# Mixing a spectrum's modes with 128-row weights instead of pairs of 64-row weights

**Profile.** One profiled execution on the slowest core, in us unless ns is written; L12 is line 12 of the kernel. 1 busy time (PEld: TensorE's weight loads), 2 busy tenths in 40 slices (PEclk: granted clock), 3 DMA queues, 4 the chain that ended last, 5 costly groups with the idle time before them and its releaser, 6 DMA issues.

```text
span 2911.9 us, 65904 instructions
## 1 busy us (share of the span) xinstructions
PE 2561.6 (88%) x23485; PEld 1969.7 (68%) x23741; DVE 1745.9 (60%) x5018; ACT 1372.1 (47%) x2757; POOL 1165.0 (40%) x1069
## 2 busy tenths in 40 slices
PE   7999999999999997559249999999999999999987
PEld 5565756575657434323138888888888888888987
DVE  3433343334333534565779877778787878877843
ACT  0422142214221421234237677666676666776764
POOL 2100010001000000000276777777777777777774
PEclk6999799979997996569569999999999999999998
DMA  2100010001000000000511112111111111121111
GB/s 89 66 0 0 2 66 0 0 2 66 0 0 2 1 0 5 2 0 1 169 50 45 50 50 51 51 50 50 50 51 50 51 51 49 49 52 50 51 50 37
DMA packets 45736, 106.20 MB, mean 36 GB/s; under 512 B 23041, under 2 KB 23361, under 8 KB 44673
## 3 DMA queue, kind: packets, MB, share of 16 engines
q0 software_dynamic: 33792, 69.27, 9.2%
q1 hardware_dynamic: 11633, 32.67, 3.3%
HBM read 101.34 MB, written 0.53 MB: 35 GB/s over the span
## 4 chain that ended last, share of the span: by engine, by line
PE 34%; POOL 7%; issue 5%; DVE 5%; ACT 0%; DMA 0%; SPq 0%; DVEq 0%; POOLq 0%; ACTq 0%; another core or an unknown queue 0%
PE me_bank L1811 13%; PE me_bank L1797 10%; POOL me_got L2128 7%; PE me_bank L1787 3%; PE me_bank L1802 1%; PE me_bank L1860 1%; PE me_bank L1963 1%; PE me_bank L1896 1%; PE me_bank L1833 1%; PE me_bank L1746 1%; PE me_bank L1871 1%; DVE me_places L1711 1%; DVE me_places L1710 1%; PE me_bank L1883 0%; PE me_bank L1847 0%
## 5 line engine op out<-in xcount | busy, mean ns | idle before, releaser
L2128 POOL DMA_INDIRECT me_got<-in_table,me_rows x1024 | 1078.0, 1053 | 325.8 <-issue 311.9
L1811 PE MATMUL me_bank<-me_tab,me_wt 128*128 128x128 f32 x4096 | 587.4, 288 | 16.0 <-ACT me_wt L1823 12.6
L1811 PEld LDWEIGHTS me_bank<-me_tab,me_wt 128*128 128x128 f32 x4096 | 511.4, 196 | 54.9 <-issue 34.5
L1797 PE MATMUL me_bank<-me_split,me_spread 128*128 128x128 bf16 x6144 | 436.7, 222 | 51.0 <-issue 37.9
L1797 PEld LDWEIGHTS me_bank<-me_split,me_spread 128*128 128x128 bf16 x6144 | 395.4, 99 | 69.2 <-issue 4.1
L1823 ACT ACTIVATE me_wt<-me_bank 128x512 f32<-128x512 f32 x512 | 305.7, 597 | 288.1 <-remote 155.2
L1817 ACT ACTIVATE me_penalty<-me_bank,me_threshold 128x512 bf16<-128x512 f32 x512 | 348.6, 681 | 84.9 <-PE me_bank L1787 82.3
L398 POOL TENSOR_SCALAR mixw<-mixw,const 128x4608 f32<-128x4608 f32 x4 | 48.2, 12054 | 627.2 <-DMA mixw<-in_mixw 627.2
L598 PE MATMUL bank<-relu,head_now 128*128 128x512 f32 x512 | 273.2, 626 | 0.0
L606 PEld LDWEIGHTS bank<-const,relu 128*128 128x128 f32 x1536 | 201.7, 192 | 91.8 <-issue 91.8
L1323 POOL MEMSET sa_ones<- 128x1 f32 x1 | 0.1, 99 | 576.7 <-POOLq L1183 576.7
(11 more groups left out here) (323 smaller groups left out, 3889.7 us busy)
## 6 DMA issues: line engine op xcount, KB each, us to landing
mixw<-in_mixw SPq DMA_DIRECT2D x4, 4608.0 KB, 13.7
me_got<-in_table,me_rows POOLq DMA_INDIRECT x1024
me_got<-in_spread SPq DMA_DIRECT2D x1, 2048.0 KB, 7.5
xin<-in_xin SPq DMA_DIRECT2D x1, 896.0 KB
const<-in_const SPq DMA_DIRECT2D x1, 578.5 KB
me_got<-in_table,me_rows_cls POOLq DMA_INDIRECT x32, 2.6
out_h<-h SPq DMA_DIRECT2D x1, 512.0 KB, 4.4
tok_const<-in_tok_const SPq DMA_DIRECT2D x1, 194.0 KB, 2.3
```

What stands on the lines that cost most here:

```text
L1797: pe.matmul(bank[DS[n % 2]][:, 128 * i:128 * i + 128], spread[:, 4 * (n % BATCHES) + i, :], split[k][:, tokens(n)], start=(i == 0 and k == ...
L1811: ins = pe.matmul(o, wt[:, n % 2, 128 * i:128 * i + 128], tab[:, d, 4 * b + i, :], start=(b == 0 and i == 0), stop=(b == BATCHES - 1 and i ...
L2128: pool.indirect_dma_start(got[:, hd, j, :], None, io["table"], bass.IndirectOffsetOnAxis(rows[:, side, hd, j:j + 1], 0)).then_inc(gathered ...
```

**Starting point.**

| | before |
|---|---|
| time, median of 3 runs | 2921.27 us (2914.54 to 2923.36) |
| profiled execution's own time | 2913.7 us |
| its span | 2911.9 us |
| TensorE busy (PE) | 2561.6 us, 88% |
| TensorE weight load (PEld), overlaps PE | 1969.7 us, 68% |
| VectorE busy (DVE) | 1745.9 us, 60% |
| ScalarE busy (ACT) | 1372.1 us, 47% |
| GpSimd busy (POOL) | 1165.0 us, 40% |

**Reference program.**

```python
def fourier_layer(x, fw_i):
    Bm, C, M, N = x.shape
    x_ft = jnp.fft.rfft2(x, s=(M, N), norm='ortho')
    w_lo = fw_i[0, ..., 0] + 1j * fw_i[0, ..., 1]
    w_hi = fw_i[1, ..., 0] + 1j * fw_i[1, ..., 1]
    lo = jnp.einsum('bixy,ioxy->boxy', x_ft[:, :, :M1, :M2], w_lo)
    hi = jnp.einsum('bixy,ioxy->boxy', x_ft[:, :, -M1:, :M2], w_hi)
    out_ft = jnp.zeros(x_ft.shape, dtype=x_ft.dtype)
    out_ft = out_ft.at[:, :, :M1, :M2].set(lo)
    out_ft = out_ft.at[:, :, -M1:, :M2].set(hi)
    return jnp.fft.irfft2(out_ft, s=(M, N), norm='ortho')
...
for i in range(L):
    x1 = fourier_layer(h, fw[i])
    x1 = jax.nn.relu(conv1x1(x1, w1_w[i], w1_b[i]))
    x1 = conv1x1(x1, w2_w[i], w2_b[i])
    h = h + x1
```

**Change tried.** A mode's matmul now takes both halves as one weight of 128 rows. For this the spectrum is laid apart in `apart` (a view of `g2`): for each mode 64 columns, the first 32 with the upper half's rows and zeros below, the other 32 with the lower half's rows and zeros above. Six blocks of 24 columns groups fit in the buffer; a slot is used again when its block is mixed. ScalarE copies the upper rows, GpSimd the lower rows, and GpSimd clears the buffer once a layer. The ring takes 12 mixing items of 128 rows instead of 24 of 64. The order of blocks in the tail is changed to match. The small weights are made by VectorE during the mixing, `head_now` in four parts. Far from this, in the table lookup, `split_low` does its small copy to `inv_z` ahead of a subtraction, and one semaphore serves for both.

```diff
-PLAN_MIX, PLAN_TURN = 2 * BLOCKS, 2 * PAIRS
+PLAN_MIX, PLAN_TURN = BLOCKS, 2 * PAIRS
+SLOTS = BLOCKS // 2
+XB = BM // 2
...
-        g2 = sb("mixed_w1", [128, MODES * B])
+        g2 = m["mixed_w1"]
+        apart = g2[:, :].rearrange("p (s k x m b) -> p s k x m b", s=SLOTS, k=2, m=2, b=B)
...
+        halves = spec[:, :, :, :].rearrange("p (r k) x b -> p k r x b", r=2)
...
-            wait_for(m, pe, signed, l + 1)
-            wait_for(m, pe, ready, l + 1)
+            wait_for(m, pe, pool_steps, 1 + l + 1)
             j = 0
             for blk in range(BLOCKS):
                 slot(j)
-                slot(j + 1)
-                for i in range(BM):
-                    mode = BM * blk + i
-                    for mem in range(2):
-                        rows = slice(64 * mem, 64 * mem + 64)
-                        ins = pe.matmul(ring[(j + mem) % 4][rows, B * i:B * i + B], mixf[rows, mode], specf[rows, B * mode:B * mode + B])
-                        if i == BM - 1:
-                            ins.then_inc(full, 1)
-                j += 2
+                wait_for(m, pe, upper_apart, BLOCKS * l + blk + 1)
+                wait_for(m, pe, lower_apart, (BLOCKS + 1) * l + 1 + blk + 1)
+                k, x = divmod(blk, 4)
+                for i in range(XB):
+                    for par in range(2):
+                        mode = (k + 3 * par) * KX + XB * x + i
+                        ins = pe.matmul(ring[j % 4][64 * par:64 * par + 64, 2 * B * i:2 * B * i + 2 * B], mixf[:, mode],
+                                        apart[:, blk % SLOTS, par, i].rearrange("p m b -> p (m b)"))
+                ins.then_inc(full, 1)
+                j += 1
+            wait_for(m, pe, ready, 2 * l + 1)
...
+        def tail_block(i):
+
+            return i // 2 + SLOTS * (i % 2)
+
+        def spread_apart(e, copy, l, blk, mem):
+
+            f, a, d = bases(l)
+            done = (upper_apart, lower_apart)[mem]
+            if blk == 0:
+                wait_for(m, e, lower_apart, (BLOCKS + 1) * l + 1)
+                if mem == 0:
+                    wait_for(m, e, dc_in, 2 * l + 1)
+            if blk >= SLOTS:
+                wait_for(m, e, full, f + blk - SLOTS + 1)
+            if blk % 2 == 0:
+                wait_for(m, e, td, d - TAIL + blk + 2)
+            k, x = divmod(blk, 4)
+            rows = slice(64 * mem, 64 * mem + 64)
+            copy(apart[rows, blk % SLOTS, :, :, mem], halves[rows, k, :, XB * x:XB * x + XB]).then_inc(done, 1)
...
+            if me == 0:
+                for blk in range(SLOTS):
+                    spread_apart(e, copy, l, blk, 0)
             for blk in range(BLOCKS):
-                for mem in range(2):
-                    rows = slice(64 * mem, 64 * mem + 64)
-                    item(j, [lambda j=j, rows=rows, blk=blk: copy(g[rows, BN * blk:BN * blk + BN], ring[j % 4][rows, 0:BN])])
-                    j += 1
+                item(j, [lambda j=j, blk=blk: copy(g[:, BN * blk:BN * blk + BN], ring[j % 4][:, 0:BN])])
+                j += 1
+                if me == 0 and blk < SLOTS:
+                    spread_apart(e, copy, l, SLOTS + blk, 0)
+                if me == 1 and blk == 1:
+                    small_weights(e, l)
+                if me == 1 and blk in (3, 5, 7, 9):
+                    head_weights(e, l, (blk - 3) // 2)
...
+        def head_weights(dve, l, part):
+            k = 2 * OG * NQ // 4
+            at = slice(k * part, k * part + k)
+            ins = dve.tensor_tensor(hw[:, at, :], grow(C("eye32"), 1, k),
+                                    grow(m["head_w"][:, bass.ds(l, 1), at].rearrange("p l c -> p (l c)"), 2, 32), ALU.mult)
+            if part == 3:
+                ins.then_inc(ready, 1)
...
             def _(pool):
+                pool.sem_inc(lower_apart, 1)
+                for blk in range(BLOCKS):
+                    spread_apart(pool, pool.tensor_copy, 0, blk, 1)
                 with pool.Fori(1, LAYERS) as l:
                     wait_for(m, pool, weights_in, 16 * l + 16)
                     sign_mixing_weights(pool, m)
+                    wait_for(m, pool, full, chunk_bases(l - 1, CHUNKS - 1, FULL)[0])
+                    pool.memset(g2[:, :], 0.0).then_inc(lower_apart, 1)
+                    for blk in range(BLOCKS):
+                        spread_apart(pool, pool.tensor_copy, l, blk, 1)
...
         def split_low(dve, t, f):
             dve.wait_ge(mid_part, 2 * t + f + 1)
-            dve.tensor_tensor(split[2][:, half(f)], left[:, :], split[1][:, half(f)], ALU.subtract).then_inc(low_part, 1)
             if not isinstance(t, int) or t > 0:
                 dve.wait_ge(dense_taken, DENSE * (t - 1) + HALF * f + HALF)
             g = GH + HALF * f
-            dve.tensor_copy(inv_z[:, HALF * f:HALF * f + HALF], total[:, g:g + HALF]).then_inc(inv_ready, 1)
-            dve.wait_ge(inv_ready, 2 * t + f + 1)
+            dve.tensor_copy(inv_z[:, HALF * f:HALF * f + HALF], total[:, g:g + HALF])
+            dve.tensor_tensor(split[2][:, half(f)], left[:, :], split[1][:, half(f)], ALU.subtract).then_inc(low_part, 1)
+            dve.wait_ge(low_part, 2 * t + f + 1)
```

More of the change, by code:

```diff
@@ L181, in spectrum_of_input @@
         loads = sem("small_loads")
-        zeroed = sem("mixers_zeroed")
         blocks = sem("mixer_blocks_loaded")
@@ L208, in _ @@
                 load_mixing_weights(sp, io, m, 0)
-                sp.wait_ge(zeroed, 1)
+                sp.wait_ge(m["pool_steps"], 1)
                 for i in range(4):
@@ L219, in _ @@
                 nc.gpsimd.memset(m["mix1"][:, :, :], 0.0)
-                nc.gpsimd.memset(m["mix2"][:, :, :], 0.0).then_inc(zeroed, 1)
+                nc.gpsimd.memset(m["mix2"][:, :, :], 0.0).then_inc(m["pool_steps"], 1)
                 nc.gpsimd.memset(m["inv_in"][:, :, :, :], 0.0)
+                nc.gpsimd.memset(m["mixed_w1"][:, :], 0.0)
                 pool.wait_ge(loads, 16 * SMALL)
@@ L397, in sign_mixing_weights @@
     real = m["mixw"][:, :, 0, :]
-    pool.tensor_scalar(real, real, m["const"][:, c:c + 1], None, ALU.mult).then_inc(m["signed"], 1)
+    pool.tensor_scalar(real, real, m["const"][:, c:c + 1], None, ALU.mult).then_inc(m["pool_steps"], 1)
 def fourier_layers(nc, io, m):
@@ L424, in fourier_layers @@
         qb, yb, ring = bank[0:2], bank[2:4], bank[4:8]
-        weights_in, signed = m["weights_in"], m["signed"]
+        weights_in, pool_steps = m["weights_in"], m["pool_steps"]
         ready = sem("layer_weights_ready")
@@ L436, in fourier_layers @@
         q_in = sem("head_added")
+        upper_apart, lower_apart = sem("upper_spread_apart"), sem("cleared_and_lower_spread_apart")
         gv = g2[:, :].rearrange("p (k b x) -> p k b x", k=KYP, b=B)
@@ L447, in bases @@
         def bases(l):
-            return l * ITEMS, l * ACT_ITEMS + 1, l * DVE_ITEMS + 1
+            return l * ITEMS, l * ACT_ITEMS + 1, l * DVE_ITEMS + TAIL
         def chunk_bases(l, ch, size):
@@ L470, in slot @@
                         wait_for(m, pe, ta, a)
-                        wait_for(m, pe, td, d)
+                    wait_for(m, pe, td, d + j - 3)
                 elif j % 2 == 0:
@@ L481, in pe_layer @@
                 slot(j)
-                slot(j + 1)
-                for i in range(BM):
-                    mode = BM * blk + i
-                    for mem in range(2):
-                        rows = slice(64 * mem, 64 * mem + 64)
-                        ins = pe.matmul(ring[(j + mem) % 4][rows, B * i:B * i + B], mixf[rows, mode], specf[rows, B * mode:B * mode + B])
-                        if i == BM - 1:
-                            ins.then_inc(full, 1)
-                j += 2
+                wait_for(m, pe, upper_apart, BLOCKS * l + blk + 1)
[9 more added lines that the diff above has]
+            wait_for(m, pe, ready, 2 * l + 1)
             for blk in range(BLOCKS):
                 slot(j)
-                taken(2 * blk + 1)
+                taken(blk)
                 ins = pe.matmul(ring[j % 4][:, 0:BN], w1[:, :], g[:, BN * blk:BN * blk + BN])
@@ L507, in pe_layer @@
             assert j == HEADPART
+            wait_for(m, pe, ready, 2 * l + 2)
             size = SHORT if last else FULL
@@ L528, in pe_layer @@
                     wait_for(m, pe, td, dcount + blk - 3)
-                pe.matmul(ring[blk % 4][:, 0:BN], w2[:, :], g[:, BN * blk:BN * blk + BN]).then_inc(full, 1)
+                k = tail_block(blk)
+                pe.matmul(ring[blk % 4][:, 0:BN], w2[:, :], g[:, BN * k:BN * k + BN]).then_inc(full, 1)
+        def tail_block(i):
[14 more added lines that the diff above has]
+            copy(apart[rows, blk % SLOTS, :, :, mem], halves[rows, k, :, XB * x:XB * x + XB]).then_inc(done, 1)
         def ring_waits(pe, a, d):
@@ L664, in take_layer @@
             j = 0
+            if me == 0:
+                for blk in range(SLOTS):
+                    spread_apart(e, copy, l, blk, 0)
             for blk in range(BLOCKS):
-                for mem in range(2):
```

(43 more changed lines are left out.)

**Effect.** The kernel now needs 3.2% less time.

The kernel after takes 2823.76 us (median of 4 runs, 2818.15 to 2834.84) against 2917.97 us before, measured beside it (2914.54 to 2923.36): a ratio of 0.9681, 95% interval 0.9658 to 0.9704. The forecast counted from 2921.27 us; the kernel before, measured beside this one, took 3.3 us less.

What follows compares the result with a forecast made beforehand. TensorE was taken to bound the kernel in mixing, with VectorE setting when mixing starts. 4 x 18 us of mixing plus about 4 x 3 us of waiting, less some 4 us: 80 us saved, 2841 us, range 2825 to 2884.

Steps and rivals of the forecast that it cites:

- the full clock: In the mixing, the new matmuls fill more of the array and start without the pause, so TensorE holds full clock; 7 in 10.
- the mixing itself: Mixing stage of each layer: from 30.72 us to some 12.5 us, counted as 4 x 18 us saved.
- A GpSimd spread: GpSimd's copies for the mixing: 1.0 us for 384 elements, 12.6 us a layer, half of these inside the tail's adds.
- TensorE was put at about as much as GpSimd: In the mixing stage, GpSimd and TensorE were taken as about equal, at some 12.5 us a layer.
- Pauses: TensorE's waiting between layers before mixing, 4.28 us long: about 4 x 3 us saved.
- A loss of 4 us in the first layer: First layer, where nothing hides the first spreads: some 4 us taken off the saving.
- the change in the table lookup: The table lookup's small copy: its change should be worth nothing much.

**Why the prediction was right in its direction and missed in size.**

The forecast was 2841 us, with a range of 2825 to 2884; the kernel took 2823.76 us. The direction and the two mechanisms, fewer instructions and the full clock, were right; the sizes failed. Four terms of the sum were mis-sized, three of them too low a gain: the sum gave 80 us, the stages measured 95.2. The largest miss is the mixing itself, forecast at 72 us and measured at 80.8. That the time lies just below the range comes from the base: counted from 2921.27 us the range stood for savings of 37 to 96 us, and 94.2 lies inside, but the kernel before, measured again beside the new one, took 3.3 us less.

**The main cause.** Mixing went from 123.5 us over the four layers to 42.7 us, 80.8 of the 94.2 us saved. Two factors make this, and they multiply. Before, a layer's mixing was 576 instructions of 30.87/576 = 53.6 ns, all at a granted clock of 0.50. In the last layer after, it is 288 instructions of 29.7 ns at 1.00. The halved count is the change itself. The doubled clock has two sources. From the second layer on, the clock was lost with the pause ahead of the mixing (second layer of before: 1.00 from 331.0 to 333.0 us, a mean of 0.60 to 335.4, the pause's end, then 0.50; in the first layer it stood at 0.50 before the pause began). With only the small weights moved, the same 576 old matmuls ran at 1.00 throughout where the pause was 0.74 us, and took 16.91 us. And the old matmuls never brought it back once lost, in 30 us of work without a gap, while the new ones did within some 6 us: with the small weights put back ahead of the mixing, behind pauses of 3.48 to 7.43 us, they still took only 10.1 to 12.3 us, and the kernel 2842.06 us. So most of the gain comes with the new matmuls: 73.5 us with them alone, against 16.1 us with the small weights alone. In the traces, from the last matmuls ahead of the first layer to the last layer's transposes, it is 79.8 and 26.1 us, and 94.8 with both, so the two parts overlap by some 11 us.

**Mixing: 18 us saved in each layer was forecast, 72 in all; 80.8 us were measured.** Two estimates under this term were too high. A GpSimd spread (a copy of 384 elements into the zeroed buffer) was put at 1.0 us, by the nanoseconds an element of GpSimd's sign change (12054 ns for 4608 elements), and twelve of them (12.1 us by that figure, where the prediction has 12.6) were to share the bound with TensorE at some 12.5 us a layer; one takes 0.51 us, and in the last layer the mixing runs at TensorE's own pace. The in-place multiplication took 2.6 ns an element, the copy 511/384 = 1.3 ns. And TensorE was put at about as much as GpSimd, which was the author's estimate; no run shows it. At the full clock the 288 instructions took 8.55 us, 29.7 ns each. With the streamed columns halved to 32 an instruction still took 29.6 ns, and the 64-row matmuls took 29.4 ns with 32 columns and with 64: here an instruction's time does not depend on its rows, nor on whether 32 or 64 columns are streamed. All four have 64 columns of weights in common, but no run varied these, so whether the time is the loading of the weights or a fixed time per instruction stays open. The 64-row matmuls with 32 columns took 53.6 ns at a granted clock of 0.50 and 29.4 ns at 1.00.

The first three layers' mixings took 11.28 to 11.43 us. At 29.7 ns the 288 instructions take 8.55 us, as in the last layer; of what is above that, the first and third layers lost 1.9 us each in the stretch with the clock below 1.00 (66 instructions begun in the first 3.81 us and 88 in the first 4.47 us, 2.0 and 2.6 us of work at 29.7 ns) and about 1 us behind it, at the full clock; the second lost all of its 2.9 us at the full clock, inside the loop. Of the 8.8 us above the forecast, 4.3 are the last layer's alone.

**Pauses: about 12 us forecast, 8.4 measured.** VectorE's chain did leave the path. But in the two layers that begin at the loop's head, TensorE now sits for 3.12 and 3.07 us with nothing in the profile to hold it, and with the small weights moved alone it sat there for 2.75 and 2.69 us; if it was there before, it lay hidden under VectorE's 4.28 us. Only the last layer, behind the loop, lost its pause whole (3.54 us to none). What fills the gap at the loop's head was not tried.

**A loss of 4 us in the first layer, for spreads that nothing hides: it did not come.** ScalarE and GpSimd finish the first pair of spreads 2.90 us after TensorE's last matmul, less than the 5.44 us of before, and the later ones keep ahead of the matmuls; the first layer's mixing took 11.43 us, as the next two did.

**Left out: the `w1` stage, 6.0 us.** The sum put it at nothing, without a reason. Before, it followed the mixing at the half clock (0.50 for its first 2.5 to 5.0 us) and now it starts at the full one (1.00 from its first us in all four layers); over the four layers it went from 46.6 to 40.6 us. Here a clock regained in one stage also paid at the start of the next.

The full clock, given 7 chances in 10, came, but the reason given, that the new matmuls fill more of the array and start without the pause, joined two things that the experiments separate: with a pause of only 0.74 us even the old matmuls keep the clock at 1.00, and behind pauses of 3.48 us and more the new ones regain it. And the pause did not go: in three layers 2.90 to 3.12 us of it stayed. That the change in the table lookup is worth nothing much agrees with the 0.4 us by which all that follows the Fourier layers' transposes got shorter, but it was not tried alone.

**What to carry to other kernels.**

Look at the granted clock of a stage as well as at its busy share: a stage that is busy in 10.00 of 10.00 us can run at a granted clock of 0.50 through to its end, and then what came just before it, a pause of 3.5 to 4.3 us here, can cost far more than its own length (with the pause of 3.54 us cut to 0.74, the mixing behind it took 14 us less). For short matmuls count instructions: 128 rows in place of 64 and 64 streamed columns in place of 32 were free here (29.4 to 29.7 ns an instruction in all four forms, at 1.00), so zeros that let two small matmuls become one paid. When a wait is taken off the path, ask what may be hidden beneath it: here 3.1 us were left at the head of a loop.

**What the runs showed of the hardware that was not expected.**

- Streaming twice the columns made the kernel 43.6 us faster in one run, all else left as it was: the 64-row matmuls with 64 columns came back from 0.50 to 1.00 behind the same 4.28 us pause, those with 32 columns did not in 30 us. Matmuls of 128 rows with 32 columns came back too, to 1.00 within 6 us of their start.
- Behind each pause of 3.48 us and more the mixing was at 0.50 at the latest 0.2 us after its start. A TensorE without a gap did not bring the clock back by itself: in the mixing of before 194 instructions filled 10.00 us of 10.00 at 0.50.
- A pause of 3.12 us at the loop's head left the clock at 1.00 in the second layer after; one of 3.07 us in the third was followed by 0.69 and 0.56; with the small weights alone, 2.75 us was followed by 0.50 at once, and behind 2.69 us the clock fell some 2 us into the mixing. In the second layer the mixing took 11.42 us although the clock was at 1.00 throughout, against 8.55 us in the last: beside the clock, something costs time inside the loop. The first 192 instructions took 7.37 us, 38.4 ns each, and 0.44 us of idle time stood ahead of the next. What it is was not tried.
- The first 40 us vary. The last group of matmuls ahead of the first layer began at 32.05 us before, at 31.75 after and at 39.40 to 40.00 in the four kernels tried, which leave that part as it is. So their profiled spans hold some 8 us that have nothing to do with what they change. What makes the difference was not tried.
